# Steps and slots of the second layer's early gathers in a two-layer graph attention kernel

## The diff under test

The step at which quad j is gathered early is now `max(16 + j, 2 * j + 7)` instead of `19 + j`. In step order that is 16, 17, ..., 25 for quads 0 to 9, then 27, 29 and 31; before it was 19, 20, ..., 31 for quads 0 to 12. `seen_pairs` follows from the step, and `early_slots` from `seen_pairs`: its two thresholds, 20 and 27 pairs, stay. Quads 6 to 8 have one early slot instead of two. ScalarE's exponentials and VectorE's sums of a quad move with its step.

```diff
@@ -33,7 +33,7 @@
 EARLY_BUFS = 2
 TAIL_BUFS = 6
 LAG = 4
-FIRST_EARLY = 19
+FIRST_EARLY = 16
 TABLE_LAG = 5
 SLOPE = 0.2
 EPS = 1e-5
@@ -76,10 +76,12 @@
     assert x.shape[1] == D and NQ > 4 and NQ % 2 == 0 and NG % 2 == 0 and FIRST_EARLY > 2 * LAG
 
     EARLY = NG // 2
-    STREAM_EARLY = NG - FIRST_EARLY
+    step_of = [max(FIRST_EARLY + j, 2 * j + TABLE_LAG + 2) for j in range(EARLY)]
+    STREAM_EARLY = sum(step < NG for step in step_of)
+    at_step = {step: j for j, step in enumerate(step_of) if step < NG}
 
     def seen_pairs(j):
-        return min(FIRST_EARLY + j, NG) - TABLE_LAG
+        return min(step_of[j], NG) - TABLE_LAG
 
     def early_slots(j):
         return 1 + (8 * seen_pairs(j) >= 5 * NG) + (32 * seen_pairs(j) >= 27 * NG)
@@ -88,7 +90,7 @@
         return 2 * (GATHERS - early_slots(a // 2))
 
     assert all(2 * j + 1 < seen_pairs(j) for j in range(STREAM_EARLY))
-    assert all(early_slots(j) < DIRECT for j in range(STREAM_EARLY)) and 0 < STREAM_EARLY < EARLY
+    assert all(early_slots(j) < DIRECT for j in range(STREAM_EARLY)) and 0 < STREAM_EARLY < EARLY and step_of[STREAM_EARLY - 1] == NG - 1
     assert all(early_slots(j) <= early_slots(j + 1) <= DIRECT for j in range(EARLY - 1))
 
     tables = [nc.dram_tensor(f"table{layer}", [N + 1, GROW], F32).ap() for layer in range(2)]
@@ -551,9 +553,8 @@
 
             for m in range(NG - LAG + 1):
                 gather_first(m)
-                j = m + LAG - 1 - FIRST_EARLY
-                if j >= 0:
-                    gather_early(j, range(QUAD))
+                if m + LAG - 1 in at_step:
+                    gather_early(at_step[m + LAG - 1], range(QUAD))
             last = [(j, t) for j in range(STREAM_EARLY, EARLY) for t in range(0, QUAD, 2)]
             for m in range(NG - LAG + 1, NG):
                 j, t = last.pop(0)
@@ -782,8 +783,8 @@
                     relu_pair(a - 1, a - 1, a + 1, not steady and a == 1)
                 if attending:
                     exps(0, a)
-                if g > FIRST_EARLY:
-                    early_exps(g - FIRST_EARLY - 1)
+                if g - 1 in at_step:
+                    early_exps(at_step[g - 1])
                 if steady or a >= 1:
                     copy_ht(a - 1, not steady and a == 1)
                     copy_table(a - 1, a - 1)
@@ -1678,9 +1679,8 @@
                 a, p = g - LAG, g % 2
                 listing, packing, attending, norming = g >= 1, g >= 2, a >= 0, a >= 1
                 lists, packs, norm = Listing(g - 1, 1 - p), Packing(g - 2), Norm(a - 1)
-                j = g - FIRST_EARLY - 1
-                summing = j >= 0
-                summed = Early(j) if summing else None
+                summing = g - 1 in at_step
+                summed = Early(at_step[g - 1]) if summing else None
                 if attending:
                     put_back(0, a)
                     add_direct(a)
```

## The computation

```python
h = relu(layernorm(x))
x = x + layer0(h, adj)         # 1 head, width 128
h = relu(layernorm(x))
x = x + layer1(h, adj)         # 4 heads of 32
# a layer, per head:
Wh = h @ W
e = leaky_relu(f_src[:, None] + f_dst[None, :], 0.2)
e = where(adj != 0, e, -inf)
out = softmax(e, axis=-1) @ Wh
```

## Baseline

| what | value |
|---|---|
| time, median of 3 runs | 1189.42 us (1188.73 to 1190.27) |
| the profiled execution's own time | 1188.16 us |
| its span in the profile | 1186.4 us |
| PE busy | 864.2 us (73%) |
| DVE busy | 696.3 us (59%) |
| ACT busy | 593.5 us (50%) |
| POOL busy | 650.5 us (55%), 663 instructions |
| queue q1 (adjacency and tables) | 277.65 MB, 59.4% of 16 engines' span |
| queue q0 (gathers) | 37.84 MB, 12.5% of 16 engines' span |
| gathers | L514 320, L533 80 + 36, L547 108 + 96 |
| DMA share, 480 to 720 us | 1.00 to 1.02 |
| DMA share, 720 to 790 us | 0.90 |
| DMA share, 790 us to the end | 0.22 to 0.32 |

### Profiler output for the unedited kernel

How to read it: one execution, slowest core, us unless ns; L and a number is a source line. 1 busy time by engine, 2 the same in 40 slices (tenths; PEclk the granted TensorE clock), 3 DMA queues, 4 the chain that set the end, 5 groups by cost and what they waited for, 6 DMA issues and landing times.

```text
span 1186.4 us, 17843 instructions
## 1 busy us (share of the span) xinstructions
PE 864.2 (73%) x4448; PEld 631.3 (53%) x4448; DVE 696.3 (59%) x3393; ACT 593.5 (50%) x1748; POOL 650.5 (55%) x663
## 2 busy tenths in 40 slices
PE   0776697787877787787877787765551577788787
PEld 0552254564545455454654455544541567788776
DVE  7134546655654765666577766775536554566675
ACT  2771446676676767666666766665331111122221
POOL 1000444354345335455656777777776777777771
PEclk9985568878788878977788868865575776676787
DMA  8799999999999999999999999942122233332331
GB/s 287 282 362 391 411 397 402 384 411 388 388 408 391 393 398 409 398 388 396 394 384 405 394 383 373 393 155 46 41 56 49 63 68 69 66 72 67 73 75 34
DMA packets 86433, 324.57 MB, mean 274 GB/s; under 512 B 16897, under 2 KB 41814, under 8 KB 53568
## 3 DMA queue, kind: packets, MB, share of 16 engines
q1 hardware_dynamic: 49328, 277.65, 59.4%
q0 software_dynamic: 20544, 37.84, 12.5%
q10 hardware_dynamic: 16464, 7.98, 2.6%
HBM read 316.02 MB, written 12.85 MB: 277 GB/s over the span
## 4 chain that ended last, share of the span: by engine, by line
DMA 32%; PE 24%; POOL 19%; issue 11%; ACT 8%; DVE 5%; ACTq 0%; SPq 0%; DVEq 0%; POOLq 0%
DMA ring<-adj 31%; PE ps_code L1006 10%; POOL shared L547 8%; POOL ring L547 7%; PE ps_sum L949 3%; PE ps_sum L954 3%; POOL shared L514 2%; PE ps_move L929 2%; ACT shared L637 1%; POOL ring L533 1%; ACT shared L700 1%; PE ps_sum L951 1%; PE ps_sum L945 1%; PE ps_h L909 1%; PE ps_h L973 1%
## 5 line engine op out<-in xcount | busy, mean ns | idle before, releaser
L514 POOL DMA_INDIRECT shared<-table,idx_all x320 | 319.9, 1000 | 390.8 <-DVE idx_all L1640 300.3
L1006 PE MATMUL ps_code<-ring,fold_w 128*128 128x512 fp8e5 x1024 | 349.2, 474 | 90.1 <-DMA ring<-adj 89.1
L1006 PEld LDWEIGHTS ps_code<-ring,fold_w 128*128 128x128 fp8e5 x1024 | 104.3, 115 | 235.6 <-issue 192.3
L547 POOL DMA_INDIRECT shared<-table,idx_all x108 | 107.2, 992 | 37.0 <-issue 37.0
L1585 DVE COPY keys<-ps_h 128x2 f32<-128x2 f32 x32 | 5.1, 160 | 200.3 <-PE ps_h L965 200.3
L533 POOL DMA_INDIRECT early_buf<-table,idx_all x80 | 89.7, 1121 | 40.8 <-issue 23.5
L547 POOL DMA_INDIRECT ring<-table,idx_all x96 | 93.0, 969 | 29.3 <-issue 29.3
L677 ACT ACTIVATE pick<-shared 128x1024 f32<-128x1024 uint8 x64 | 67.1, 1048 | 69.6 <-PE ps_sum L954 69.6
L685 ACT ACTIVATE score<-score 128x34 f32<-128x34 f32 (+3 forms) x64 | 17.2, 269 | 168.2 <-DVE score L1266 167.9
L949 PE MATMUL ps_sum<-shared,ident 128*128 128x128 f32 x464 | 90.7, 341 | 8.3 <-DVE own L1355 7.9
L663 ACT ACTIVATE code_sb<-ps_code 128x512 f32<-128x512 f32 x64 | 38.1, 595 | 111.8 <-PE ps_code L1006 111.8
(11 more groups left out here) (212 smaller groups left out, 1968.6 us busy)
## 6 DMA issues: line engine op xcount, KB each, us to landing
ring<-adj SPq DMA_DIRECT2D x256, 1024.0 KB, 9.2
shared<-table,idx_all POOLq DMA_INDIRECT x428, 2.6
table<-tab ACTq DMA_DIRECT2D x16, 264.0 KB, 17.1
out<-x_sb SPq DMA_DIRECT2D x32, 128.0 KB, 2.0
table<-tab ACTq DMA_DIRECT2D x27, 132.0 KB, 10.0
ring<-table,idx_all POOLq DMA_INDIRECT x132, 2.6
early_buf<-table,idx_all POOLq DMA_INDIRECT x80, 5.8
table<-tab SPq DMA_DIRECT2D x5, 132.0 KB, 2.1
```

What stands on the lines that cost most here:

```text
L514: nc.gpsimd.indirect_dma_start(to, None, tables[0][0:N, :], bass.IndirectOffsetOnAxis(ap=idx_all[:, 2 * m + s, k:k + 1], axis=0), bounds_c ...
L547: nc.gpsimd.indirect_dma_start(to, None, tables[1], bass.IndirectOffsetOnAxis(ap=idx_all[:, 2 * a + s, k:k + 1], axis=0))\
L1006: done = nc.tensor.matmul(ps_code[:, s, :], fold_w[:, fold, :], ring8[:, slot, k, :, 0], start=(fold == 0), stop=(fold == FOLDS - 1))
```

## Measured

New time over old: 1.0107, so slower.

| | before | after |
|---|---|---|
| time, median of 5 runs | 1189.93 us (1188.73 to 1195.15) | 1202.33 us (1201.85 to 1202.81) |
| the profiled execution's own time | 1188.16 us | 1202.81 us |
| its span | 1186.4 us | 1200.7 us |
| gathers in the stream beside the first layer's | 80 | 68 |
| late gathers | 204 | 216 |

The changed kernel takes 12.4 us more; the ratio is 1.0107, with a 95% interval of 1.0086 to 1.0129, which is 10.2 to 15.3 us. GpSimd (POOL) is busy for 6 us less and the end still comes later.

A forecast was written before the change was run, and what follows sets the result against it. The adjacency stream was taken to set the pace to about 783 us, GpSimd from 809 us. 1189.4 + 15.4 (twelve more late gathers) - 2.5 (twelve fewer in the stream) = 1202.3 us, range 1197.5 to 1206 us.

The forecast's parts named there:

- What carries the loss: Late part: the twelve gathers dropped from the stream return as late gathers on the end's path, 15.4 us more.
- The late gathers: After the stream: GpSimd issues 216 instead of 204, never waiting for a free buffer; 12 x 1.28 = 15.4 us more.
- The stream: Saturated adjacency stream: 12 fewer gathers at about 0.23 us each save near 2.8 us, taken as 2.5 us.
- The backlog: GpSimd late in the stream: 24 fewer gathers only shrink what the store wait at 809 us already absorbs; no gain.
- The strongest rival: Late in the stream: GpSimd's backlog delays the releasing store; 31 us leave, end near 1174 us; faster given 0.03.
- the whole pace up to the store: Up to about 783 us: adjacency transfers set the pace, the chain then passing through the table store to GpSimd.
- A step that held for the kernel before and not wholly after: Late gathers: only issue stands between them, never a wait for a free buffer; 1.28 us each.

## Afterwards

### Why the prediction was right in direction and size

The main cause of the outcome: twelve gathers were moved from the stream, where they ran beside the adjacency transfers, to the part after the flag, where GpSimd issues gathers back to back and its time for them sets the end; they cost about 15 us there and had cost about 2.6 us in the stream. The forecast was 1202.3 us and the measurement 1202.33 us. So close an agreement is luck, since the difference to the kernel before is known only to 10.2 to 15.3 us and a second set of runs gave 1201.92 us; the terms are what counts.

1. **What carries the loss.** The forecast put the loss on the dropped slots and nothing on the new steps. With the new slots on the old steps the kernel took 1201.90 us, 1.0107 times the time of before, the same ratio as the whole change. With the new steps and the old slots it took 1189.21 us, against 1188.70 us for the kernel before, no measurable difference.

2. **The late gathers, forecast 12 x 1.28 = 15.4 us.** In the trace the stretch of late gathers grew from 260.7 us (204 gathers) to 277.2 us, and in a second profile of the changed kernel to 275.9 us (216 gathers): 16.5 and 15.2 us more. Twelve gathers added behind the stream of the kernel before, into buffers that nobody reads, cost 15.25 us (1203.95 us against 1188.70 us, by the interval 12.5 to 19.4 us). So it is GpSimd's time for a gather, 0.944 us and 0.30 us of issue at the median, 1.28 us in the mean with the slower ones, and not the added scores and sums on VectorE and TensorE. The Trainium skill, in "GPSIMD Engine Reference", section "When to use GPSIMD", states that GpSimd is the only option for gathers and for the software generation of DMA descriptors. All 640 gathers of this kernel are issued there; no run here tried another engine.

3. **The stream, forecast 2.5 us less.** The forecast took 0.23 us for a gather from the busy share of the gathers' DMA queue, 2.8 us for twelve, and rounded that down to 2.5 us without a reason. With 52 more in-stream gathers the kernel before took 11.4 us more, 0.22 us each (by the interval 0.15 to 0.27 us), so 12 fewer are worth 2.6 us by the measured price (1.8 to 3.2 us). The first late gather started 2.7 us sooner in one profile of the change and 2.4 us in another. The price is shown; that these last two readings are wholly that price is not, because the profile of the new slots on the old steps, also with 12 gathers fewer, had its first late gather at 900.0 us, 0.4 us later than before. One profile of each is also too few: the stream's last code matmul started at 787.3 us in the kernel before, at 785.5 us in a second profile of the same stream (that of the twelve unread late gathers), and at 785.6 and 786.0 us in the two profiles of the change. The Trainium skill, in "DMA: Bandwidth & Descriptors", section "Queues, rings and completion order", states that each DMA engine takes turns between its queues packet by packet; that agrees with a gather that takes time from the adjacency transfers beside it, 0.22 us here.

4. **The backlog, forecast worth nothing.** The strongest rival had GpSimd's backlog late in the stream hold the release of the last part, that is, the first gather into the freed ring, which also waits for a store of table rows; taking 24 gathers out of steps 26, 28 and 30 would then bring 31 us. After the change the backlog is gone (idle times of 9.80, 8.77 and 11.66 us in these steps), and the release came only 3.6 us sooner, at 805.52 us instead of 809.15 us. The wait for the store grew from 1.37 to 3.48 us. The new steps with the old slots also take the 24 gathers out of these steps, but add none behind the stream: with idle times of 7.97, 10.32 and 12.68 us there the kernel took 1189.21 us against 1188.70 us. GpSimd's room was worth nothing that could be measured (by the interval from 0.8 us less to 2.9 us more).

   The forecast's reason, that the wait for the store absorbs the backlog, holds only narrowly. In the profile of the kernel with twelve unread late gathers, which up to the flag does the work of before, the store had landed in time, the release came at 807.59 us right behind the gather ahead of it, and the chain from 640 us to it ran through GpSimd's gathers. In one execution the store came last at the release, with a wait of 1.37 us, and in the other the backlog. That the two are so close that taking away one alone gains little is an inference from these two profiles.

   Nor did adjacency transfers set the whole pace up to the store, as the forecast had it. In the kernel before the chain left them at 777.8 us, and the 28 us up to the start of the store at 806.08 us went through work on TensorE, VectorE and ScalarE. From 640 to 806 us they were 65% of the chain before the change, and 28% and 24% in the two profiles of the changed kernel.

5. **A step that held for the kernel before and not wholly after.** The forecast had the late gathers never wait for a free buffer. After the change the profile puts one gap before a late gather, of 0.3 us, down to TensorE's sum, and in the second profile four, of 1.2 us in all. None is longer than the 0.30 us of issue that stand before the other gathers, so no time was lost, but it shows how close TensorE is behind GpSimd in that part.

The net of the terms, 15.4 - 2.5 = 12.9 us, compares with 12.4 us and 12.8 us in the two sets of runs.

### What to carry to other kernels

Moving a unit of work between two parts of a kernel changes its price to that of the part's own limit: a gather cost 0.22 us where the DMA engines were full and 1.27 us where GpSimd issued without a pause. Here, each of the twelve gathers was worth about 1 us net when made early; no run made more gathers of use early than the kernel before. Dropping slots to relieve GpSimd in the stream bought room that nothing was waiting for. That an engine never pauses does not make it the limit of its part: late in the stream GpSimd also worked without a pause, and giving it 8 to 13 us of idle time in each of three steps gained nothing. For each part, ask which wait ends last there, by how much the others would miss it, and count the work on that path.

### What the runs showed of the hardware

An indirect gather of 128 rows of 528 bytes occupied GpSimd for 0.94 us at the median with the DMA engines mostly idle (late gathers, landing 2.6 to 2.7 us after issue) and for about 1.00 us in the full stream; between two in a row stood 0.30 us of issue. Its price for the whole kernel was 1.27 us in the first place and 0.22 us in the second, smaller by a factor of almost six. By the busy share of the gathers' queue the second was (13.4% of 1200.7 us - 12.5% of 1186.4 us) / 52 = 0.24 us, near the 0.22 us by which the time grew (0.15 to 0.27 us by its interval): in a full stream the busy share of a small queue was a good price for its transfers. The gathers came out of the others' share: with the 52 added gathers the DMA engines moved 393 GB/s from 200 to 440 us, without them 394 GB/s, at a busy share of 1.00 both times.
